# A deeper ring of gathered rows, self scores inside the sweep, and edge attributes handled elsewhere, in a graph network kernel

### Which function is being tuned?

```python
def gatv2_layer(x, Wl, bl, Wr, br, att, Wres, bias, src, dst):
    xl = x @ Wl.T + bl
    xr = x @ Wr.T + br
    m = jax.nn.leaky_relu(xl[src] + xr[dst], NEG_SLOPE)
    e = m @ att
    emax = jax.ops.segment_max(e, dst, num_segments=N)
    ex = jnp.exp(e - emax[dst])
    denom = jax.ops.segment_sum(ex, dst, num_segments=N)
    alpha = ex / denom[dst]
    out = jax.ops.segment_sum(alpha[:, None] * xl[src], dst, num_segments=N)
    return out + x @ Wres.T + bias
loops = jnp.arange(N, dtype=edge_index.dtype)      # each node is also its own neighbour
src = jnp.concatenate([edge_index[0], loops])
dst = jnp.concatenate([edge_index[1], loops])
h = jax.nn.relu(gatv2_layer(emb, ..., src, dst))
out = gatv2_layer(h, ..., src, dst)
x = _layernorm(x + out)
# then a network with a maximum over edges (uses edge_weight), an equivariant one
# (uses edge_attr_4 and edge_attr_8), and one with a normalised sum, each over the same src, dst
```

### What does the change do?

- The attention sweeps use a ring of 16 groups and loops unrolled 16 times (`LONG`); the other sweeps keep 8.
- The self scores no longer come before the sweep. SyncE loads the finished xl and xr of 7 windows at a time within the sweep, and VectorE makes add, leaky slope, product with `att` and sum in groups 2 to 15. The sums of weights and biases that the old form needed go from `prepare`.
- In all five sweeps the last group gathers one tile instead of four, as no edge lies in the last three tiles.
- GpSimd gathers `ew` and `ea4` (14 gathers) at the end of attention sweep 0 instead of in `attention_nodes`. There GpSimd, not VectorE, splits `ew` into three bf16 parts, after four batches of loads, then gathers `ea8`; ScalarE, not VectorE, reorders `ea8`, and one store at the end writes all of it instead of seven. The nine stores of `ew` parts are issued between loads of batches 4 and 5.

```diff
-STEP = GROUP * UNROLL
+LONG = 2 * UNROLL
+STEP = GROUP * LONG
+LIVE = (EDGES + WINDOWS * (P - 1)) // P
...
+def uses(q, r, ring, unroll=UNROLL):
+
+    return r * (unroll // ring) + q // ring
+
+
+def rows_gathered(g, q, r):
+
+    missing = TILES - LIVE if isinstance(g, int) and g == TILES // GROUP - 1 else 0
+    return 16 * (GROUP * (r + 1) - missing)
...
-                for i in range(2):
-                    dve.tensor_tensor(t.att_bsum[i][:, :], t.att_cols[i][:, 0:1], t.att_cols[i][:, 1:2], ALU.add)
-                dve.wait_ge(s_wt, 1)
-                for i in range(2):
-                    last_sum = dve.tensor_tensor(t.att_wsum[i][:, :], t.att_wt[i][:, 0, :], t.att_wt[i][:, 1, :], ALU.add)
-                    for k, v in enumerate((bl, br, att)):
-                        act.dma_start(t.att_cols[i][:, k:k + 1], v.rearrange("(p o) -> p o", o=1)).then_inc(s_w, 16)
+                    act.dma_start(t.att_row[i][:, :], row(att)).then_inc(s_w, 16)
+                    act.dma_start(t.att_col[i][:, :], att.rearrange("(p o) -> p o", o=1)).then_inc(s_w, 16)
...
-def gather_rows(pool, t, groups, table, width, rows, s_rows_used, s_gathered):
+def gather_rows(pool, t, groups, table, width, rows, s_rows_used, s_gathered, ring=UNROLL):
     for g in range(groups):
-        q = g % UNROLL
-        wait(pool, s_rows_used, g - UNROLL + 1)
-        for j in range(GROUP):
+        q = g % ring
+        wait(pool, s_rows_used, g - ring + 1)
+        for j in range(min(GROUP, LIVE - g * GROUP)):
             n = g * GROUP + j
             pool.indirect_dma_start(out=rows[:, q, j, 0:width], out_offset=None, in_=table,
                                     in_offset=bass.IndirectOffsetOnAxis(ap=t.src[:, n:n + 1], axis=0)).then_inc(s_gathered[q], 16)
+
+
+def edge_gather(pool, t, out, source, name, b):
+
+    return pool.indirect_dma_start(out=out, out_offset=None, in_=source.rearrange("(n o) -> n o", o=1),
+                                   in_offset=bass.IndirectOffsetOnAxis(ap=t.offsets[name][:, b:b + 1], axis=0))
...
-                def attributes(b):
-                    gather(pool, ew[:, b, :], t.ew_all, "ew", b).then_inc(s_ew[b], 16)
-                    gather(pool, ea4_block(b).rearrange("p e k -> p (e k)"), t.ea4_all, "ea4", b).then_inc(s_ea4[b], 16)
-                    wait(pool, s_ea8_rows, b - 1)
-                    gather(pool, ea8[:, b % 2, :], t.ea8_all, "ea8", b).then_inc(s_ea8[b % 2], 16)
-                run_batches([(0, slabs), (3, attributes)])
+                for b in range(4):
+                    slabs(b)
+                split_bf16(pool, Chain(pool, s_pool), t.ew[:, :, :], [ew_parts[:, i] for i in range(3)], ew_rest[:, :, :])
+                pool.engine_nop().then_inc(s_split, 1)
+                for b in range(BLOCKS):
+                    edge_gather(pool, t, ea8[:, b, :], t.ea8_all, "ea8", b).then_inc(s_ea8[b], 16)
+                for b in range(4, NBATCH):
+                    slabs(b)
             @block.sync
-                def ea8_store(b):
-                    sp.wait_ge(s_ea8_rows, b + 1)
-                    sp.dma_start(t.ea8_rows[b * P:(b + 1) * P], ea8_rows[:, b % 2]).then_inc(s_ea8_out[b % 2], 16)
-                run_batches([(0, slabs), (5, ea8_store)])
+                for b in range(5):
+                    slabs(b)
                 sp.wait_ge(s_split, 1)
                 for i in range(3):
                     for k in range(3):
                         sp.dma_start(t.ew_rows[:, 3 * i + k, :].rearrange("(b p) e -> p b e", p=P), ew_parts[:, i]).then_inc(s_ew_out, 16)
+                for b in range(5, NBATCH):
+                    slabs(b)
+                sp.wait_ge(s_ea8_rows, BLOCKS)
+                sp.dma_start(t.ea8_rows.rearrange("(b p) k e -> p b (k e)", p=P), ea8_rows[:, :, :, :].rearrange("p b k e -> p b (k e)")).then_inc(s_ea8_out, 16)
+                sp.wait_ge(s_ew_out, 16 * 9)
+                sp.wait_ge(s_ea8_out, 16)
                 for p in range(4):
                     sp.wait_ge(s_saved[p], 16 * ((NBATCH + 3 - p) // 4))
-                sp.wait_ge(s_ew_out, 16 * 9)
-                for p in range(2):
-                    sp.wait_ge(s_ea8_out[p], 16 * ((BLOCKS + 1 - p) // 2))
             @block.vector
...
-                for b in range(BLOCKS):
-                    dve.wait_ge(s_ew[b], 16)
-                split_bf16(dve, step, ew[:, :, :], [ew_parts[:, i] for i in range(3)], ew_rest[:, :, :])
-                dve.engine_nop().then_inc(s_split, 1)
             @block.scalar
+                def eights(b):
+                    act.wait_ge(s_ea8[b], 16)
+                    act.activation(ea8_rows[:, b], ea8[:, b, :].rearrange("p (e k) -> p k e", k=8), ACT.Copy).then_inc(s_ea8_rows, 1)
...
                     act.dma_start(own_row[:, b], node_batch(t.xl[0], b)).then_inc(s_in[b], 16)
+                attributes(0)
                 exps(0)
                 for b in range(NBATCH):
...
                         store(b - 2)
-                    if b >= 3:
-                        attributes(b - 3)
-                for b in range(NBATCH - 3, NBATCH):
-                    attributes(b)
+                    if b + 1 < NBATCH:
+                        attributes(b + 1)
+                    if b >= 2:
+                        eights(b - 2)
                 store(NBATCH - 2)
+                eights(NBATCH - 2)
                 store(NBATCH - 1)
+                eights(NBATCH - 1)
...
-                    pe.wait_ge(s_ea4[b], 16)
...
                 skips(0)
+                attributes(0)
                 for b in range(NBATCH):
                     turn(b)
                     if b + 1 < NBATCH:
                         skips(b + 1)
                     products(b)
-                    if b >= 3:
-                        attributes(b - 3)
-                for b in range(NBATCH - 3, NBATCH):
-                    attributes(b)
+                    if b + 1 < NBATCH:
+                        attributes(b + 1)
...
-        biased = sb("biased", [P, 2, BATCH, P])
-        own_leaky = sb("own_leaky", [P, 2, BATCH, P])
+        own_l = sb("own_l", [P, 2, BATCH, D])
+        own_r = sb("own_r", [P, 2, BATCH, D])
             def _(pool):
-                gather_rows(pool, t, groups, t.xl[layer], D, rows, s_total, s_gathered)
+                gather_rows(pool, t, groups, t.xl[layer], D, rows, s_total, s_gathered, LONG)
+                if layer == 0:
+                    for b in range(BLOCKS):
+                        edge_gather(pool, t, t.ew[:, b, :], t.ew_all, "ew", b).then_inc(s_attributes, 16)
+                        edge_gather(pool, t, t.ea4[:, b * P:(b + 1) * P, :].rearrange("p e k -> p (e k)"), t.ea4_all, "ea4", b).then_inc(s_attributes, 16)
+                    pool.wait_ge(s_attributes, 16 * 2 * BLOCKS)
+                def own_rows(g, q, r):
+
+                    if isinstance(g, int) and g < 2:
+                        batches = [g]
+                    elif isinstance(g, int) and g % 2 == 0 and 2 <= g // 2 - 1 < NBATCH:
+                        batches = [g // 2 - 1]
+                    else:
+                        batches = []
+                    for b in batches:
+                        wait(sp, s_own, 4 * (b - 1))
+                        sp.dma_start(own_l[:, b % 2], node_batch(t.xl[layer], b)).then_inc(s_own_in[b % 2], 16)
+                        sp.dma_start(own_r[:, b % 2], node_batch(t.xr[layer], b)).then_inc(s_own_in[b % 2], 16)
+
...
             @block.scalar
             def _(act):
...
-
-                for b in range(NBATCH):
-                    biased_b(b)
-
                 def peak_g(g, q, r):
                     wait(act, s_max, g + 1)
-                    wait(act, s_stored[q % 4], 16 * uses(q, r, 4))
+                    wait(act, s_stored[q % 4], 16 * uses(q, r, 4, LONG))
                     act.activation(acc[:, q % 4, :, C], run_max[:, bass.ds(g * GROUP + 1, GROUP)], ACT.Copy).then_inc(s_peak, 1)
...
-
-                def own_b(b):
-                    pe.wait_ge(s_own_leaky, b + 1)
-                    for w in range(BATCH):
-                        last = pe.matmul(banks[:, 5 + 2 * (b % 2), 3 * P + w:3 * P + w + 1], own_leaky[:, b % 2, w, :],
-                    last.then_inc(s_own, 1)
-
                 for b in range(NBATCH):
                     right_b(b)
-                run_batches([(0, both_b), (1, own_b)])
                 pe.wait_ge(s_right_taken, NBATCH)
-                pe.wait_ge(s_own_taken, NBATCH)
                 def z_g(g, q, r):
-                    wait(pe, s_gathered[q], 16 * GROUP * (r + 1))
-                    wait(pe, s_window[q % 4], 16 * (GROUP + 1) * (uses(q, r, 4) + 1))
+                    wait(pe, s_gathered[q], rows_gathered(g, q, r))
+                    wait(pe, s_window[q % 4], 16 * (GROUP + 1) * (uses(q, r, 4, LONG) + 1))
                     wait(pe, s_hot, g + 1)
                     wait(pe, s_leaky, g - 1)
                     for j in range(GROUP):
...
-                def own_leaky_b(b):
```

(93 more changed lines are left out.)

40 lines of the change are left out of this document (6 added, 34 removed).

### Where does the old version spend its time?

One profiled execution on the slowest core, in us unless ns is written; L12 is line 12 of the kernel. 1 busy time (PEld: TensorE's weight loads), 2 busy tenths in 40 slices (PEclk: granted clock), 3 DMA queues, 4 the chain that ended last, 5 costly groups with the idle time before them and its releaser, 6 DMA issues. The chain is left out here.

```text
span 6014.0 us, 136102 instructions
## 1 busy us (share of the span) xinstructions
PE 4512.3 (75%) x27718; PEld 3660.6 (61%) x27718; DVE 4084.3 (68%) x15331; ACT 2611.9 (43%) x7057; POOL 4188.3 (70%) x4752
## 2 busy tenths in 40 slices
PE   6888888768888887699999977988888734444443
PEld 5777777657777775577777755666666533333332
DVE  3777777657777776499899975877788644444444
ACT  2666666426666664322222226878888610000003
POOL 3777777537777775577777755777777567777773
PEclk7999999979999999899999988999999955555556
DMA  6877778758887776599999963555555535555552
GB/s 160 190 184 183 185 184 184 179 161 193 185 183 184 183 183 168 152 219 220 211 209 210 214 153 101 162 156 159 156 159 158 151 89 106 106 106 106 106 106 68
DMA packets 1330550, 972.69 MB, mean 162 GB/s; under 512 B 178525, under 2 KB 1258845, under 8 KB 1330250
## 3 DMA queue, kind: packets, MB, share of 16 engines
q1 hardware_dynamic: 752122, 445.80, 28.4%
q0 software_dynamic: 139056, 288.54, 21.9%
q10 hardware_dynamic: 439216, 236.72, 16.5%
HBM read 601.41 MB, written 375.05 MB: 162 GB/s over the span
## 5 line engine op out<-in xcount | busy, mean ns | idle before, releaser
L598 POOL DMA_INDIRECT as_rows<-xl,src x1664 | 1584.8, 952 | 608.4 <-issue 506.0
L598 POOL DMA_INDIRECT ms_rows<-ha,src x832 | 796.9, 958 | 273.1 <-issue 250.3
L598 POOL DMA_INDIRECT es_rows<-sv,src x832 | 805.7, 968 | 253.6 <-issue 252.6
L598 POOL DMA_INDIRECT ns_rows<-xd,src x832 | 790.6, 950 | 263.2 <-issue 253.2
L1063 PE MATMUL as_banks<-ident,as_rows 128*128 128x128 f32 x3328 | 677.6, 286 | 315.4 <-DMA as_rows<-xl,src 300.1
L2350 PE MATMUL ns_total<-ns_rows,ns_pick 128*128 128x129 f32 x1664 | 430.0, 439 | 638.0 <-DMA ns_rows<-xd,src 589.9
L2350 PEld LDWEIGHTS ns_total<-ns_rows,ns_pick 128*128 128x128 f32 x1664 | 372.7, 329 | 695.2 <-DVE ns_pick L2362 452.3
L1063 PEld LDWEIGHTS as_banks<-ident,as_rows 128*128 128x128 f32 x3328 | 507.5, 193 | 382.1 <-issue 367.6
L2362 DVE TENSOR_SCALAR ns_pick<-iota_f,dstrel 128x128 f32<-128x128 f32 x832 | 265.1, 319 | 563.5 <-PE ns_total L2350 563.5
L1064 PE MATMUL as_banks<-as_hot_t,as_xr 128*128 128x128 f32 x3328 | 647.8, 277 | 0.0
L1124 DVE SCALAR_TENSOR_TENSOR as_leaky<-as_banks,as_leaky 128x512 f32<-128x512 f32 x416 | 287.6, 691 | 479.2 <-ACT as_leaky L1002 447.2
(11 more groups left out here) (389 smaller groups left out, 10532.4 us busy)
## 6 DMA issues: line engine op xcount, KB each, us to landing
slab_att<-as_acc ACTq DMA_DIRECT2D x416, 260.0 KB
as_xr<-xr SPq DMA_DIRECT2D x1664, 64.0 KB
slab_equi<-es_acc SPq DMA_DIRECT2D x208, 512.0 KB, 3.1
slab_max<-ms_acc ACTq DMA_DIRECT2D x208, 258.0 KB
slab_norm<-ns_acc SPq DMA_DIRECT2D x208, 258.0 KB
as_dst_row<-dst_rows SPq DMA_DIRECT2D x416, 128.0 KB
ms_hb<-hb SPq DMA_DIRECT2D x832, 64.0 KB
as_rows<-xl,src POOLq DMA_INDIRECT x1664
```

The lines of the kernel that those rows point to most:

```text
L598: pool.indirect_dma_start(out=rows[:, q, j, 0:width], out_offset=None, in_=table, in_offset=bass.IndirectOffsetOnAxis(ap=t.src[:, n:n + 1] ...
```

### How fast was the old version?

| what | value |
|---|---|
| median of 3 runs | 6019.3 us (6013.6 to 6022.1) |
| the profiled execution | 6015.9 us, its span 6014.0 us |
| busy over the span: PE, DVE, ACT, POOL | 75%, 68%, 43%, 70% |
| mean granted clock of TensorE | 0.873 of full speed |
| one gather on POOL (L598), attention sweeps | 952 ns busy, then 0.30 us of issue; next one 1.25 us after |
| busy in 500 to 1155 us (655 us, attention sweep 0): PE, DVE, POOL | 550.9, 477.9, 495.9 us |
| attention sweep 0: first gather, last gather | 79.7 us, 1154.8 us |
| attention nodes: first load of GpSimd | 1183.0 us |

### What was predicted before the run?

GpSimd's gathers were taken to pace five sweeps making up most of the kernel. Ring waits 57, node stage 9 and last groups 5 sum to 71 us, so 6019.3 falls to 5948 us, range 5930 to 5967 us.

### Faster or slower?

New time over old: 0.9932, so faster.

The changed kernel takes 5984.8 us, the median of 4 runs (5980.3 to 5993.0), against 6020.7 us before; the ratio is 0.9932, with a 95% interval of 0.9919 to 0.9944. A second measurement of the same kernel gave 5978.2 us against 6022.0 us (0.9926, 0.9909 to 0.9942). The profiled execution took 5986.9 us, with a span of 5984.9 us.

What follows compares the result with a forecast made beforehand.

Steps and rivals of the forecast that it cites:

- the gathers pace the sweeps: All five sweeps: GpSimd's 832 gathers of 128 rows set the pace, so any delay to its list delays the end.
- a ring of 16 takes the waits away: Attention sweeps: 16 groups give GpSimd 80 us of work ahead, removing its two slot waits, 56.7 us together.
- The reason given for the waits: Attention sweeps: self scores hold TensorE, VectorE and ScalarE about 37 us a layer before the first group can be used.
- the whole 56.7 us come back: Attention sweeps: all of GpSimd's removed waiting for ring slots, 56.7 us, was taken as gain.
- fall where the ring gives slack: First 16 groups: about 30 us of VectorE self-score work and extra loads fit the slack; the backlog is worked off later.
- the term of 57 us: Attention sweeps: the gain from removing GpSimd's two slot waits, 56.7 us, entered in the sum as 57.
- the self scores' move starts the sweep 30 us earlier: Attention sweeps: without the self scores ahead of it, the sweep proper starts some 30 us earlier.
- The node stage: Between the attention sweeps: about 21 us of split and stores goes, one 3.6 MB store costs 12 us; 9 us kept.
- The 14 gathers behind sweep 0: End of attention sweep 0: the moved gathers, about 18 us, fit the sweep's drain.
- The shorter last group: All five sweeps: at most 3.7 us each, under 1 us where engines are nearly as slow; 5 us taken in all.
- The strongest way to a slower time: Attention sweeps: VectorE and larger loops stay slower than the gathers, 0.4 us a group, about 6115 us; slower 0.03.

### Why was the prediction right in direction and wrong in size?

The main cause of the measured gain is the deeper ring: GpSimd, whose gathers pace both attention sweeps, waited 56.7 us for free slots before the change and 2.7 us after it. With ring and unrolling put back to 8 groups and everything else as changed, it waited 50.6 us again and the kernel took 6012.4 us, against 5978.2 us for the whole change on the same chip and 6022.0 us for the kernel before. With the ring at 16 and the self scores put back ahead of the sweeps it took 5965.5 us.

- That the gathers pace the sweeps, and that a ring of 16 takes the waits away: right, both in the waits and in the runs. The reason given for the waits, that the self scores stand ahead of the sweep, holds only in part: with a ring of 8 and the self scores moved into the sweep they were 50.6 us, 13.1 us for the first slot and the rest in 15 pieces, nearly all while VectorE did the self scores.
- That the whole 56.7 us come back, as the self scores "fall where the ring gives slack": this step failed. In the profiled executions the gathers of the two sweeps ended 37.2 us sooner, 7.5 us of it by the six gathers dropped, so that the term of 57 us gave 30. The prediction counted the added VectorE work as time on VectorE, which has slack, and not what it does to GpSimd, which has none. The sum, the leaky slope and the product of the self scores read two inputs from SBUF, and a gather that begins meanwhile is held: it takes up to 1.86 us instead of 0.94. Of the 34 us that waits and dropped gathers should give in sweep 0, 11 us were gone, and 16 of 30 in sweep 1; in the first 160 us of each sweep, gathers that began within these operations lost 8.3 and 7.1 us against 0.944 us each. With three of the four operations replaced by ones of the same length with one input, the two sweeps' gathers took 1042.9 and 1047.0 us and the kernel 5963.9 us, a ratio of 0.9902 against 0.9932 and 0.9926 for the change: 14 to 18 us of 6020 (the intervals of the ratios, of 0.003 to 0.004 in width, overlap a little; the gathers of the profiled runs, 2110 us for the change, 2107 us when it was measured again and 2090 us here, say the same). With the self scores ahead of the sweeps, and as many such operations added within them without any load, the ratio went from 0.9906 to 0.9929 (these intervals overlap a little too), and the gathers of the two sweeps from 2098 to 2115 us. It is not the loads: with ten of fourteen cut from 448 to 64 KB a sweep, the gathers stayed as slow, at 2115 us.
- That the self scores' move starts the sweep 30 us earlier and so helps: right about the start (first group used at 110.9 us against 133.4 us, 22 us), wrong as a gain. With a deep ring the engines behind the gathers catch up, in 4.0 us a group against the 5.0 us of its gathers, so an earlier start is worth nothing: with the ring of 16 and the self scores back ahead of the sweeps the kernel was 12.7 us faster than the whole change.
- The node stage, 9 us forecast: 7.1 us measured. From the issue of the single store at its end to the next sweep's first instruction it took 11.7 us, where 12 us were worked out. The 14 gathers behind sweep 0 ended 14 us before its drain did.
- The shorter last group, 5 us forecast: nothing that shows in the attention sweeps. The gathers end 3.7 us earlier there, and the drains behind them grew by 4.6 and 2.4 us. In the maximum sweep GpSimd's wait for the next stage grew from 24.5 to 29.0 us. So the engines behind the gathers seem to hold the last groups; no run takes this part back by itself.
- The strongest way to a slower time, a backlog that is never worked off, did not come: in sweep 0 TensorE waited for rows again after 280 us, and it did so in 239 groups of both sweeps.

Together: 57 + 9 + 5 = 71 us were forecast. Of the 35 us that did not come, the held gathers are 14 to 18 us by the ratios, the last groups 5 us and the node stage 2 us. Some 10 to 14 us stay. The profiled executions show where a part of them lies: behind the first 160 us the gathers lost 4.4 us more in sweep 0 and 8.1 us more in sweep 1 than before the change. About 6 of these 12.5 us fell on gathers that begin within VectorE's `as_hot_t` operation of every group, which holds them as well: there were 67 instead of 44 in sweep 0 and 66 instead of 43 in sweep 1. Why more of them begin there is not shown. The other 6 us are gathers of 0.95 us instead of 0.94, and this is not explained. Neither the ring of 16 nor the self scores within the sweep account for it alone: with a ring of 8, and with the self scores ahead, the gathers behind the first 160 us lost 5 to 8 us a sweep more than before the change too.

### What carries over to other kernels?

Where one engine's list paces a stage, first give it room to run ahead; moving other work out of the stage's beginning is worth little once it has that. Price work put onto an idle engine also by what it shares with the pacing one: on VectorE, beside GpSimd gathers, a reduction, or an operation whose other input is in PSUM, cost the gathers nothing here, one with two SBUF inputs did. One tensor input in SBUF is no safeguard by itself, as the TENSOR_SCALAR below shows, so look for gathers above their usual time and at what runs on VectorE when they begin. And a tile cut from the end of a pipelined loop pays only where the gathers, and not the engines behind them, set the last steps.

### What did the runs show of the hardware that I had not expected?

A gather that begins inside a VectorE operation of 128x896 with two SBUF inputs ends later by the rest of that operation less about 0.12 us, up to 0.92 us later (21 gathers at the start of the changed kernel's first sweep, and 27 in the kernel with the operations added and no loads, fit this to within 0.02 us). Such an operation was not longer when it began during a gather. The accumulation of the sweeps (SCALAR_TENSOR_TENSOR, one input in SBUF and one in PSUM) does not do it: in 100 to 240 us of a second profile of the changed kernel, 21 gathers that begin within it took 0.945 us in the mean, and 7 that begin within each of the two TENSOR_TENSOR 1.35 and 1.26 us.

The TENSOR_SCALAR that makes `as_hot_t`, with one tensor input in SBUF (bf16) and a scalar for each partition, holds gathers too, before the change and after it. The timeline of the changed kernel:

```profile
728.75 0.48 DVE L1151 TENSOR_SCALAR as_hot_t<-as_dst_row,iota_p 128x512 f32<-128x512 bf16 x1
...
728.89 1.17 POOL L599 DMA_INDIRECT as_rows<-xl,src  x1 [0.30 <-issue]
```

The gather begins 0.34 us before that operation ends and is 0.23 us longer. This operation is held in turn: when it begins 0.47 to 0.59 us after a gather did, it can take up to 0.73 us instead of 0.48 (35 times in the two attention sweeps of the changed kernel it took more than 0.6 us), and never more than 0.49 us when it begins 0.10 to 0.44 us after.

The loop bodies of 16 groups need instruction fetches that those of 8 do not. The page of the changed kernel has

```profile
q14 instruction: 459, 3.76, 0.2%
```

packets and MB, where it was 114 and 0.93 before, and is 114 again with the ring and unrolling of 8. In the waits of 600 to 1100 us of the changed kernel VectorE and ScalarE then wait on nothing that the profile shows, up to 4.6 us at a time:

```profile
DVE as_leaky L1093 <- issue: 29.3, 12, 4.6
ACT as_masked L1006 <- issue: 19.0, 12, 3.9
```

With unrolling of 8 the first of these is 4.9 us in 5 pieces. What it costs here is not measured, as no run has the ring of 16 without the long loop bodies. GpSimd's list has no loop, and GpSimd waits for slots in pieces of 0.3 us only (2.7 us in all), so I take it for little; in a kernel that VectorE bounds it might be more.
